# Attention stage: the matmuls that make v moved ahead of the decay-weighted scores

## The diff under test

In `stageA` the block that makes v (8 token tiles, each with 8 matmuls over the input channels and a ScalarE copy out of PSUM) is moved, with its `yield`s, from the end of the stage to the place behind the scaling of `kr` and ahead of the scores. One `yield` that stood between the ktm copy and v is gone. The instructions are the same, only their order changes.

```diff
--- before.py
+++ after.py
@@ -639,6 +639,25 @@
                 krts.append(b.emit("vector", lambda e, krsl=krsl, ksl=ksl, ccol=ccol:
                             e.tensor_scalar(krsl, ksl, ccol, None, ALU.mult), inc="ve"))
             yield
+            b.wait("tensor", wv_t)
+            for t128 in range(NT128):
+                bank = bankA if t128 % 2 == 0 else bankB
+                use_bank(bank)
+                for ic in range(NDC):
+                    lhs = xn2[:, ic * TH + t128 * 128: ic * TH + (t128 + 1) * 128]
+                    rhs = Bp["w1"][:, ic * 128:(ic + 1) * 128]
+                    b.emit("tensor", lambda e, bank=bank, lhs=lhs, rhs=rhs,
+                           st=(ic == 0), sp=(ic == NDC - 1):
+                           e.matmul(bank[:, 0:128], lhs, rhs, start=st, stop=sp))
+                mt = b.tok("pe")
+                dst = v_tm[:, t128 * DI + p * 128:t128 * DI + (p + 1) * 128]
+                b.wait("scalar", mt)
+                et = b.emit("scalar", lambda e, dst=dst, bank=bank: e.copy(
+                    dst, bank[:, 0:128]), inc="ac")
+                pa_free[id(bank)] = et
+                if t128 % 2 == 1:
+                    yield
+            v_done[p] = b.tok("ac")
             b.wait("tensor", qk_tok)
             for n in range(NCH):
                 use_bank(bankA)
@@ -678,26 +697,6 @@
                          e.copy(kdst[:, :], tb[:, :]), inc="ac")
             ptb_free[id(tb)] = ev1
             a_ktm[p] = ev1
-            yield
-            b.wait("tensor", wv_t)
-            for t128 in range(NT128):
-                bank = bankA if t128 % 2 == 0 else bankB
-                use_bank(bank)
-                for ic in range(NDC):
-                    lhs = xn2[:, ic * TH + t128 * 128: ic * TH + (t128 + 1) * 128]
-                    rhs = Bp["w1"][:, ic * 128:(ic + 1) * 128]
-                    b.emit("tensor", lambda e, bank=bank, lhs=lhs, rhs=rhs,
-                           st=(ic == 0), sp=(ic == NDC - 1):
-                           e.matmul(bank[:, 0:128], lhs, rhs, start=st, stop=sp))
-                mt = b.tok("pe")
-                dst = v_tm[:, t128 * DI + p * 128:t128 * DI + (p + 1) * 128]
-                b.wait("scalar", mt)
-                et = b.emit("scalar", lambda e, dst=dst, bank=bank: e.copy(
-                    dst, bank[:, 0:128]), inc="ac")
-                pa_free[id(bank)] = et
-                if t128 % 2 == 1:
-                    yield
-            v_done[p] = b.tok("ac")
             a_end[p] = (b.tok("pe"), b.tok("ve"), b.tok("ac"))
 
         def drain(g):
```

## What the kernel has to compute

```python
x = L0_attn_x                      # (8, 2048, 1024)
xn = _layernorm(x)
x = x + attn(xn) + ffn(xn)

def attn(x, Wq, Wk, Wv, Wa, ba, Wo, gamma, beta):
    xn = layernorm(x) * gamma + beta
    q, k, v = heads(xn @ Wq), heads(xn @ Wk), heads(xn @ Wv)
    alpha = sigmoid(heads(xn @ Wa + ba))
    k = k / maximum(norm(k), NORM_EPS)
    # for every t and head:
    #   S = a_t[..., None] * S + k_t[..., None] * v_t[..., None, :]
    #   o_t = einsum('bhji,bhj->bhi', S, q_t)
    return out.reshape(Bx, Tx, D_INNER) @ Wo + x

def ffn(x):
    h = silu(tlin(x, w1)) * tlin(x, w2)      # 1024 -> 4096
    h = gelu(tlin(h, h1))                    # 4096 -> 4096
    h = gelu(tlin(h, h2))                    # 4096 -> 4096
    return tlin(h, w3)                       # 4096 -> 1024
```

## Baseline

| what | value |
|---|---|
| time, median of 3 runs | 3125.23 us (3124.26 to 3125.65) |
| profiled execution: its own time | 3125.0 us |
| profiled execution: span of the core shown | 3123.4 us |
| spans of the eight cores | 3108.4 to 3123.4 us |
| PE busy | 2713.2 us (87%) |
| DVE busy / ACT busy | 396.5 us (13%) / 448.9 us (14%) |
| scores, L651: idle of PE before them, released by the mask product L663 | 83.8 us |
| ktm copy, L678, ACT, 128x1024, 8 of them | 1.01 us each |
| share of the chain that ended last: PE | 85% |

### Profiler output for the unedited kernel

How to read it: one execution, slowest core, us unless ns; L and a number is a source line. 1 busy time by engine, 2 the same in 40 slices (tenths; PEclk the granted TensorE clock), 3 DMA queues, 4 the chain that set the end, 5 groups by cost and what they waited for, 6 DMA issues and landing times.

```text
span 3123.4 us, 32657 instructions; the slowest of 8 cores (3108.4 to 3123.4 us)
## 1 busy us (share of the span) xinstructions
PE 2713.2 (87%) x13024; PEld 1253.2 (40%) x13024; DVE 396.5 (13%) x809; ACT 448.9 (14%) x776; POOL 169.6 (5%) x339
## 2 busy tenths in 40 slices
PE   1599745899999999999937995569999999999998
PEld 1244323344444444444423442234444444444443
DVE  3322234100000000000142223340000000000001
ACT  2212332000110010000022113310100100010000
POOL 0011000000000000000001110000000000000000
PEclk9999876999999999999958997669999999999999
DMA  4244210444433444444433541114434434444443
GB/s 109 46 76 75 48 28 14 81 70 79 81 70 66 89 73 81 74 75 84 97 116 62 80 75 27 27 16 93 81 71 78 81 68 81 76 73 81 78 85 81
DMA packets 72085, 222.39 MB, mean 71 GB/s; under 512 B 25856, under 2 KB 25856, under 8 KB 53504
## 3 DMA queue, kind: packets, MB, share of 16 engines
q0 software_dynamic: 44928, 195.06, 36.1%
q1 hardware_dynamic: 27008, 25.25, 2.7%
HBM read 406.93 MB, written 8.39 MB: 133 GB/s over the span
## 4 chain that ended last, share of the span: by engine, by line
PE 85%; DVE 6%; DMA 3%; issue 2%; ACT 2%; SPq 0%; DVEq 0%; ACTq 0%; POOL 0%; POOLq 0%
PE ph_h L828 64%; PE pu_h L441 14%; PE pa_h L534 3%; PE pa_h L691 1%; DMA acc_h<-xf 1%; PE pa_h L789 1%; DVE xn_h L391 1%; DVE acc_h L398 1%; DMA hw_h<-h1t 1%; DVE pm_q_h L661 1%; DVE pm_q_h L663 1%; DVE cinvp_s_h L640 1%; DMA w_s_h<-wa 1%; DVE Sbf L758 0%; DVE Sbf L754 0%
## 5 line engine op out<-in xcount | busy, mean ns | idle before, releaser
L828 PE MATMUL ph_h<-hbuf_h,hw_h 128*128 128x512 bf16 x5120 | 1109.2, 380 | 24.8 <-DMA hw_h<-h1t 22.6
L828 PE MATMUL ph_h<-g_h,hw_h 128*128 128x512 bf16 x4096 | 884.4, 379 | 2.2 <-ACT g_h L836 2.2
L828 PEld LDWEIGHTS ph_h<-hbuf_h,hw_h 128*128 128x128 bf16 x5120 | 501.6, 98 | 632.4 <-issue 31.3
L828 PEld LDWEIGHTS ph_h<-g_h,hw_h 128*128 128x128 bf16 x4096 | 400.6, 98 | 485.9 <-issue 3.1
L842 DVE SCALAR_TENSOR_TENSOR acc_h<-ph_h,s3c,acc_h 128x512 f32<-128x512 f32 x32 | 24.0, 751 | 1996.4 <-PE ph_h L828 1996.4
L441 PE MATMUL pu_h<-xn_h,w1b_h 128*128 128x512 bf16 x1024 | 236.6, 385 | 37.0 <-DMA w2b_h<-w2t 37.0
L441 PE MATMUL pu_h<-xn_h,w2b_h 128*128 128x512 bf16 x1024 | 231.5, 379 | 0.0
L836 ACT ACTIVATE hbuf_h<-ph_h,hs2c 128x512 bf16<-128x512 f32 x128 | 88.0, 687 | 798.6 <-PE ph_h L828 798.6
L836 ACT ACTIVATE g_h<-ph_h,hs1c 128x512 bf16<-128x512 f32 x128 | 87.9, 687 | 781.3 <-PE ph_h L828 781.2
L441 PEld LDWEIGHTS pu_h<-xn_h,w1b_h 128*128 128x128 bf16 x1024 | 101.2, 99 | 161.9 <-issue 44.4
L441 PEld LDWEIGHTS pu_h<-xn_h,w2b_h 128*128 128x128 bf16 x1024 | 100.2, 98 | 120.8
(11 more groups left out here) (92 smaller groups left out, 827.5 us busy)
## 6 DMA issues: line engine op xcount, KB each, us to landing
hw_h<-h1t POOLq DMA_DIRECT2D x64, 1024.0 KB, 9.1
hw_h<-h2t POOLq DMA_DIRECT2D x64, 1024.0 KB, 9.0
w1b_h<-w1t POOLq DMA_DIRECT2D x64, 256.0 KB, 4.6
w2b_h<-w2t POOLq DMA_DIRECT2D x64, 256.0 KB, 5.4
hw_h<-w3t POOLq DMA_DIRECT2D x16, 1024.0 KB, 9.9
xin_h<-x SPq DMA_DIRECT2D x16, 512.0 KB, 5.2
acc_h<-xf SPq DMA_DIRECT2D x16, 512.0 KB, 6.6
out<-acc_h SPq DMA_DIRECT2D x16, 512.0 KB, 9.0
```

What stands on the lines that cost most here:

```text
L828: e.matmul(bank[:, :], lhs, rhs, start=st, stop=sp))
```

## A guess before measuring

TensorE bounds the kernel, its queue order the attention stage; 8.7 us a pair less 0.7, 0.9 and 0.8 leaves 6.3, over four pairs 25 us: 3125.2 - 25 = 3100 us, range 3092 to 3110.

## On the chip

Run time went down by 0.99%.

| | time, median | ratio to before (95% interval) |
|---|---|---|
| before | 3126.8 us | |
| after | 3094.0 us | 0.9901 (0.9889 to 0.9914) |

By the ratio of 0.9901 the kernel is 31 us faster. Three of the eight runs of before fell into the chip's slow state (3417 to 3505 us) and lift its median; the ratio goes by the fast runs alone, whose median before is 3125.2 us. The first lines of the page after show no less work: PE is as busy as before to within 1 us, DVE and ACT to within 0.1 us, the weight loads to within 6 us, and only the span is shorter.

A forecast was written before the change was run, and what follows sets the result against it.

The forecast's parts named there:

- About 8.7 us leave the tail of each pair: End of each pair, behind the transposes: v's matmuls move into TensorE's idle gap behind the q projection, saving about 8.7 us.
- The first mask product waits for v to end: 0.7 us: Start of the scoring rounds: VectorE's first mask product waits for v and a score after it, giving back 0.7 us.
- The ktm copy now releases the next load: 0.9 us: Next pair's weight load: released by ScalarE's 1.01 us ktm copy, no longer a 0.27 us v copy; 0.9 us given back.
- The projections and the state loop start at a low clock: 0.8 us a pair: Stretches behind the weight load: projections, already partly slow, and state loop start at a low clock, giving back 0.8 us.
- The strongest way to a loss: Behind the tail: 64 projection matmuls at half speed, state loop slower; eats 8 to 13 us a pair, 3128 or more.

## Looking back

### Why the prediction was right, and which of its terms were off

The change moved the 128 matmuls per pair that make v from behind the transposes to the place between the q projection and the scores. The main cause of the measured 31 us (to 3094.0 us, ratio 0.9901) is that TensorE's queue had a wait of about 9 us there, for a chain of two products and sixteen scalings on VectorE, and that v now runs inside it, so that its old length leaves the end of each pair. The runs show it. With the sixteen scalings left out the old order gained 23 us, so the chain was paid for; with them left out of the changed kernel only 3.2 us were gained, so there v covers it. With v moved into the short waits of the scoring rounds instead, the gain was 17 us, so the place counts. The `yield` that went with the change did nothing alone (3125.1 us against 3125.2).

- **Forecast of 25 us faster (3100 us, range 3092 to 3110), measured 3094.0.** The direction, the mechanism and the range held; the gain was a quarter larger than forecast.
- **"About 8.7 us leave the tail of each pair".** Right, a little small. The 8.73 us were those of one pair in one core; the median over the cores is 9.0 us, and in the first pairs, where the load waited for v's last copy too, 9.3. From the last score to the next stage the four pairs took 52.6 us before and 17.2 us after, 8.85 us a pair with all that was given back there.
- **"The first mask product waits for v to end: 0.7 us".** Wrong, it was nothing. v was sized by its old rows, 8.73 us with a granted clock of 0.78 over the stretch. Behind the dense q projection the clock was 1.00, and v took 7.31 us; the scores behind it were ready before VectorE's last scaling had ended, and from the q projection's end to the last score the pairs took 97.2 us against 97.3. The forecast had said that the clock is still high there, and then did not carry it into the sum: a block that moves takes the clock of its new place.
- **"The ktm copy now releases the next load: 0.9 us".** Too large: about 0.4 us in the first pairs and next to nothing in the second, 0.2 us a pair. Over the cores, the stretch in the two first pairs fell from 15.9 to 7.0 us, 8.9 us each, where v with its copy had been 9.3; in the second pairs the state loop began right behind v, and begins right behind the transposes now. The load for the first of the next two generators needs only the copy of the generator that used its buffers. In the chain after the change this copy starts 1.11 us behind the start of the transposes, when the first half of them is done, and takes its 1.02 us while TensorE transposes for the other generator. In the old order v stood behind both halves. So the second half left the path as the longer copy came onto it, which the sum had not looked at.
- **"The projections and the state loop start at a low clock: 0.8 us a pair".** The sign was right, the size 1.2 us: 2.6 us in the second pairs' projections, 0.5 in the state loops, 2.1 up to the end of the output projections, less 0.5 elsewhere, 4.7 us in all. For the state loops the account was right: they had begun at a clock of 1.00 behind v, began at 0.50 after the change, and won their 0.5 us back when extra matmuls kept TensorE busy through the scoring rounds. For the projections it was not. They had begun at 0.50 in the old order too, in all sixteen stretches of the eight cores, since the clock fell while TensorE waited for the weights; after the change they begin at 0.50 as well, and the clock comes back after 4.3 to 5.6 us, where it had mostly taken 2.6 to 3.2. With the extra matmuls the clock was at 1.00 through the rounds and at 0.50 again before the projections started, and their time did not fall (52.7 us against 51.7). Why it comes back later is not shown. The Trainium skill, TensorE: Matmul & The Clock Gate, section "Loop structure matters more than you think", shows a DMA wait between matmuls as the pattern that lets the clock drop; this trace agrees, with 1.00 in the rounds, 0.58 in the wait and 0.50 behind it.
- **The strongest way to a loss**, the 64 projection matmuls at half clock all through (17.0 us becoming 27.9), did not come: the sixteen stretches took 16.0 to 16.7 us. The 17.0 us at a clock of 0.82, by which the forecast sized them, were those of the slowest core, one of three stretches of before in sixteen with a late clock; the median was 15.4. So on that row alone nothing seems to have been lost (16.5 us at 0.84 in the core shown after), while the median rose by 0.9 us. A stretch whose length moves with the clock is to be taken from all cores.

Taken together: 9.1 us a pair came off, 0.2 us came back at the ktm copy and 1.2 us behind the pairs, 7.7 us net, where 8.7 less 2.4, 6.3 us, had been forecast. Three terms were too cautious by 0.4 to 0.7 us each and one too hopeful by 0.4, so the total came nearer than the terms by some luck.

### What to carry to other kernels

Look for a wait in the in-order queue of the busiest engine, and then for independent work later in the same queue whose inputs are already there at that time: as long as the work is no longer than the wait, here 7.3 us in 9.0, it adds nothing there, and its whole old length leaves the place where it stood, here 9.0 us at a lower clock. What it gave back came behind it: 5.2 of the 35.4 us here. Prefer one long wait right behind dense matmuls over many short ones: the clock is up there, while in the short ones many of the moved matmuls ran at half clock, and almost half of the gain was gone (17 us where the one long wait gave 31). For the sum take each moved block at the clock of its new place, and for a hand-over ask what its path held before and holds now, not only how long the last copy is.

### What the runs showed of the hardware

- What filling short waits costs went with the granted clock: in one and the same pair a scoring round with two batches of eight 128-column matmuls took 2.76 us at a clock of 0.50 to 0.52 (batch 1.03 us) and 2.05 us at 1.00 (batch 0.62 us). Without v a round took 2.1 us.
- Rounds in which TensorE was busy for 12.31 of 17.10 us kept the clock at 1.00; rounds with 2.38 of 12.00 us stood at 0.50. But where v was spread over the rounds and they began at the low clock, behind a wait of 8.40 us, it stayed at 0.50 over 20.40 us of which TensorE was busy for 18.53; why it rose in one pair and not in another stays open. Keeping it up did not help the projections behind the wait for weights.
- The same 64 matmuls of 512 columns behind a wait for weights began at 0.50 in every second pair of every core, and took 15.2 to 16.9 us in one execution (before the change), by whether the clock was back after about 3 us or about 6.
- The Trainium skill, Perfetto Trace Analysis, section "Optimization Strategy", says that interleaving stretches in which different engines are the limit may help. This case agrees: a stretch limited by VectorE took in the 128 matmuls of v, and the kernel took 31 us less with all its instructions kept.
